# Where the projection of an attention starts, how its last units score, and where small tables and many small loads stand

### Which function is being tuned?

```python
# first attention, x is (2, 512, 1024)
q, k, v = x @ Wq.T + bq, x @ Wk.T + bk, x @ Wv.T + bv        # 32 heads of 32
att = softmax(where(causal, q @ k.T / sqrt(32), -inf)); out = (att @ v) @ Wo.T + bo
# second attention, 16 heads of 16
def rope(x, pos):
    ang = pos[..., None] * inv                                # 8 frequencies
    x1, x2 = x[..., :8], x[..., 8:]
    return concatenate([x1 * cos(ang) - x2 * sin(ang), x2 * cos(ang) + x1 * sin(ang)])
q, k = rope(q, pos), rope(k, pos)
p = softmax(where(mask, q @ k.T / 4, -1e30)); o = p @ v
```

### Which lines change?

1. The plan gets a sixteenth step (the last K product in three pieces) and runs ten steps ahead: the first ten steps of the first group's plan stand alone at the start, and slot n of group g does step n+10 of its own plan, or, from slot 6 on, step n-6 of the next group's. So the last group has plan work in its first three units and five lone ones.
2. Lone units make their scores two heads at a time. In all units VectorE reduces two heads, takes out a turned V if there is one, and then reduces the other two.
3. The rotary tables are made on VectorE and ScalarE during the first ten steps of the first attention, not in a block between the phases.
4. The rotated q and k are written twice each, interleaved, so that the second attention loads a group's operands with four loads of 128 rows instead of 25.

```diff
+        alone = not ended and s >= alone_from
         if not ended:
             inputs_ready(g, s)
-            score_products(pe, A, Q, g, s, range(H4))
+            if not alone:
+                score_products(pe, A, Q, g, s, range(H4))
         for pair in range(2):
+            if alone:
+                score_products(pe, A, Q, g, s, PAIRS[pair])
             beside(2 * s + pair)
...
         if not ended:
-            dve.wait_ge(A.scores_ready, g * UNITS + s + 1)
-            extrema(dve, A, C, s, range(H4), scale)
-        beside(2 * s)
+            peaks(s, 0)
+            if not alone:
+                beside(2 * s, "turn")
+                peaks(s, 1)
+                beside(2 * s, "product")
...
-PIECES = (2, 2, 3, 2, 2, 2)
+PIECES = (2, 2, 3, 2, 2, 3)
...
+LEAD = len(PLAN) // 2 + 2
...
+        def ahead(g, step):
+
+            at = step + LEAD
+            return (g, at) if at < len(PLAN) else (g + 1, at - len(PLAN))
...
-                for step in range(len(PLAN)):
-                    beside(0, 0, step)
+                for step in range(LEAD):
+                    beside(0, 0, step, PLAN[step][0])
+                    if PLAN[step][0] == "turn":
+                        rope_angles(dve, rope, pos_loaded, rope_order, rope_reduced)
...
+                    if PLAN[step][:2] == ("product", 1) and PLAN[step + 1][:2] == ("product", 2):
+                        rope_waves(act, rope, rope_reduced, rope_done)
...
-                        dve.tensor_tensor(qk_pad[j][:, :, 0:8], rot[:, :, 0, :], rot_cross[:, :, 0, :],
-                                          ALU.subtract)
-                        dve.tensor_tensor(qk_pad[j][:, :, 8:16], rot[:, :, 1, :], rot_cross[:, :, 1, :],
-                                          ALU.add).then_inc(E["rotated"], 1)
+                        for half, op in ((0, ALU.subtract), (1, ALU.add)):
+                            ins = dve.tensor_tensor(
+                                qk_twice[j][:, :, half],
+                                rot[:, :, half, :].unsqueeze(3).broadcast_to((P, 32, 8, 2)),
+                                rot_cross[:, :, half, :].unsqueeze(3).broadcast_to((P, 32, 8, 2)), op)
+                        ins.then_inc(E["rotated"], 1)
...
-                    hi, lo = scratch["qk_hi"], scratch["qk_lo"]
-                    for dst, parts, c in ((q.q, (hi, lo), g), (q.kh, (hi, hi), g + 4), (q.kl, (lo, lo), g + 4)):
-                        for head in range(H4):
-                            for n, src in enumerate(parts):
-                                at = 32 * head + 16 * n
-                                sp.dma_start(dst[at:at + 16, :].bitcast(F32), src[c, 32 * head:32 * head + 16]
-                                             ).then_inc(loaded[r], 16)
+                    both = scratch["qk"][:, g].rearrange("n (f two) t -> two f n t", two=2)[0]
+                    for dst, src in ((q.q, both), (q.kh, scratch["qk"][0, g + 4]), (q.kl, scratch["qk"][1, g + 4])):
+                        sp.dma_start(dst[:, :].bitcast(F32), src).then_inc(loaded[r], 16)
```

More of the change, by code:

```diff
@@ L191, in score_products @@
                              stop=(term == len(Q.terms) - 1), skip_group_check=True)
-    last.then_inc(A.scores_ready, 1)
+    last.then_inc(A.scores_ready, len(heads) // 2)
 def turn_pair(pe, A, C, g, u, pair):
@@ L255, with fused_tensor @@
 PAIRS = ((0, 1), (2, 3))
-def fused_tensor(pe, A, Q, before, C, g, ended=False, beside=nothing, inputs_ready=nothing, values_ready=nothing):
+def fused_tensor(pe, A, Q, before, C, g, ended=False, alone_from=UNITS, beside=nothing, inputs_ready=nothing,
+                 values_ready=nothing):
     for s in range(PV_LAG if ended else UNITS):
         late = None if ended and s >= T_LAG else behind(g, s, T_LAG)
+        alone = not ended and s >= alone_from
         if not ended:
             inputs_ready(g, s)
-            score_products(pe, A, Q, g, s, range(H4))
+            if not alone:
+                score_products(pe, A, Q, g, s, range(H4))
         for pair in range(2):
+            if alone:
+                score_products(pe, A, Q, g, s, PAIRS[pair])
             beside(2 * s + pair)
@@ L295, in fused_scalar, with fused_vector @@
             lift(act.copy, A, *at, H4 - 1, act)
-def fused_vector(dve, A, C, g, r, scale, out_hi, out_lo, out_free, ended=False, beside=nothing):
+def fused_vector(dve, A, C, g, r, scale, out_hi, out_lo, out_free, ended=False, alone_from=UNITS,
+                 beside=nothing):
     def inverses(s, pair):
@@ L303, in inverses, with peaks @@
         dve.reciprocal(A.inverse[:, s % RING, heads], A.sums[:, s % RING, heads]).then_inc(A.inverse_ready, 1)
+    def peaks(s, pair):
+        dve.wait_ge(A.scores_ready, g * 2 * UNITS + 2 * s + pair + 1)
+        extrema(dve, A, C, s, PAIRS[pair], scale)
     for s in range(PV_LAG if ended else UNITS):
         late = None if ended and s >= T_LAG else behind(g, s, T_LAG)
+        alone = not ended and s >= alone_from
         if not ended:
-            dve.wait_ge(A.scores_ready, g * UNITS + s + 1)
-            extrema(dve, A, C, s, range(H4), scale)
-        beside(2 * s)
+            peaks(s, 0)
[3 more added lines that the diff above has]
+                beside(2 * s, "product")
         if late:
@@ L313, in fused_vector @@
                 lift(dve.tensor_copy, A, *late, j, dve)
-        if not ended:
+        if alone:
+            inverses(s, 0)
+            peaks(s, 1)
+        elif not ended:
             inverses(s, 0)
@@ L323, in fused_vector @@
                               ALU.subtract).then_inc(A.out_lo, 1)
-        if not ended:
+        if not ended and not alone:
             inverses(s, 1)
@@ L327, in fused_vector @@
             lift(dve.tensor_copy, A, *late, 2, dve)
-        beside(2 * s + 1)
+        if alone:
+            inverses(s, 1)
+        beside(2 * s + 1, "turn")
+        beside(2 * s + 1, "product")
 def fused_norm(pool, A, g, u):
@@ L445, in constants, with rope_buffers, rope_angles, rope_waves @@
     return C
-PIECES = (2, 2, 3, 2, 2, 2)
+class Rope:
+    pass
+def rope_buffers(sb):
+    R = Rope()
+    R.nf = 8
+    R.cos, R.sin = sb("cos", [P, NT, R.nf], F32), sb("sin", [P, NT, R.nf], F32)
+    R.pos_i, R.pos = sb("pos_i", [P, NT], I32), sb("pos", [P, NT], F32)
+    R.angle, R.turns = sb("angle", [P, NT, R.nf], F32), sb("turns", [P, NT, R.nf], F32)
+    return R
+def rope_angles(dve, R, loaded, order, reduced):
+    inv = (np.float32(1.0) / np.float32(10000.0) ** (np.arange(R.nf, dtype=np.float32) / np.float32(R.nf))
+           ).astype(np.float32)
+    turn_parts = (6.28125, 0.0019350051879882812, 3.0199157e-07)
+    magic = 12582912.0
+    ang, k = R.angle, R.turns
+    chain = Chain(dve, order, 0)
+    dve.wait_ge(loaded, 16)
+    chain(dve.tensor_copy(R.pos[:, :], R.pos_i[:, :]))
+    for f in range(R.nf):
+        chain(dve.tensor_scalar(ang[:, :, f], R.pos[:, :], float(inv[f]), None, ALU.mult))
+    for table, quarter in ((R.cos, 0.25), (R.sin, 0.0)):
+        chain(dve.tensor_scalar(k[:, :, :], ang[:, :, :], float(1 / (2 * np.pi)), quarter, ALU.mult, ALU.add))
+        chain(dve.tensor_scalar(k[:, :, :], k[:, :, :], magic, None, ALU.add))
+        chain(dve.tensor_scalar(k[:, :, :], k[:, :, :], magic, None, ALU.subtract))
+        src = ang
+        for part in turn_parts:
+            chain(dve.scalar_tensor_tensor(table[:, :, :], k[:, :, :], -part, src[:, :, :], ALU.mult, ALU.add))
+            src = table
+        chain(dve.tensor_scalar(table[:, :, :], table[:, :, :], float(2 * np.pi) * quarter, None, ALU.add))
+        chain(dve.tensor_scalar(table[:, :, :], table[:, :, :], 3.1415925, -3.1415925, ALU.min, ALU.max))
+    dve.sem_inc(reduced, 1)
+def rope_waves(act, R, reduced, done):
+    act.wait_ge(reduced, 1)
+    for t in (R.cos, R.sin):
+        act.activation(t[:, :, :], t[:, :, :], ACT.Sin).then_inc(done, 1)
+PIECES = (2, 2, 3, 2, 2, 3)
 def projection_plan():
@@ L466, with self_attention @@
 PLAN = projection_plan()
+LEAD = len(PLAN) // 2 + 2
 OF_PRODUCT = (2, 0, 1)
-SPLIT_STEP = tuple(PLAN.index(("product", 3 + n, PIECES[3 + n] - 1, PIECES[3 + n])) + 1 for n in range(3))
-def self_attention(nc, mem, sem, C, X, scratch):
+SPLIT_STEP = tuple(PLAN.index(("product", 3 + n, PIECES[3 + n] - 1, PIECES[3 + n])) for n in range(3))
+def self_attention(nc, mem, sem, C, X, scratch, rope):
     scale = (D // 32) ** -0.5
@@ L509, in self_attention @@
         sp_waits_met = sem("sa_sp_waits_met")
+        pos_loaded, rope_order = sem("pos_loaded"), sem("rope_order")
+        rope_reduced, rope_done = sem("rope_reduced"), sem("rope_done")
         LAST = SELF_GROUPS - 1
@@ L515, in staged, with has_next @@
             return vt[:, at * SEQ:(at + 1) * SEQ]
-        def has_next(g, ahead):
-            return not isinstance(g, int) or g + ahead <= LAST
+        def has_next(g, more):
+            return not isinstance(g, int) or g + more <= LAST
+        def ahead(g, step):
+            at = step + LEAD
```

(68 more changed lines are left out.)

### What does the profiler show before the change?

The page is one execution under the profiler, slowest core; times in us unless marked ns, Lnnn a source line. Parts: engine busy times, 40 slices in busy tenths (PEclk is TensorE's granted clock), DMA queues, the critical chain, the costliest instruction groups (busy, mean ns, idle before and its releaser), DMA issues. The chain is left out here.

```text
span 1746.9 us, 25973 instructions
## 1 busy us (share of the span) xinstructions
PE 1477.4 (85%) x8930; PEld 1124.0 (64%) x8930; DVE 1028.9 (59%) x2252; ACT 657.6 (38%) x1560; POOL 393.8 (23%) x513
## 2 busy tenths in 40 slices
PE   6999989999973899729885797854999999999994
PEld 4677767777752677625553665634777777777773
DVE  2355545555563456417885758566666666666657
ACT  3355445455452111116663554543222222222212
POOL 1354444445352244303330001100000000000004
PEclk9999989999985899758997798976999999999997
DMA  4101101110003665241307111004221222222207
GB/s 169 37 2 62 62 20 45 61 61 2 26 26 111 213 179 156 85 127 53 97 17 273 40 24 49 25 24 145 68 66 61 72 72 72 72 72 72 60 1 193
DMA packets 74332, 134.06 MB, mean 77 GB/s; under 512 B 8662, under 2 KB 47592, under 8 KB 73448
## 3 DMA queue, kind: packets, MB, share of 16 engines
q1 hardware_dynamic: 72488, 124.16, 21.7%
q0 software_dynamic: 1728, 8.39, 2.5%
HBM read 94.78 MB, written 33.55 MB: 73 GB/s over the span
## 5 line engine op out<-in xcount | busy, mean ns | idle before, releaser
L1882 PE MATMUL ffn_GU<-x2h,ffn_hi 128*128 128x512 f32 x704 | 277.6, 394 | 3.6 <-issue 3.6
L1882 PE MATMUL ffn_GU<-x2l,ffn_hi 128*128 128x512 f32 x704 | 275.1, 391 | 0.0
L338 POOL TENSOR_TENSOR sa_probs<-sa_probs,sa_inverse 128x128 f32<-128x128 f32 (+3 forms) x256 | 179.7, 732 | 248.4 <-DVE sa_inverse L303 248.4
L588 PE MATMUL sa_projected<-xh,wh 128*128 128x512 f32 x384 | 165.7, 432 | 27.7 <-DVE xl L698 12.1
L1991 ACT ACTIVATE ffn_gate<-ffn_GU,ffn_scales 128x512 f32<-128x512 f32 x44 | 30.3, 689 | 345.7 <-PE ffn_GU L1882 345.7
L240 ACT ACTIVATE sa_probs<-sa_S,sa_shift 128x128 f32<-128x128 f32 (+3 forms) x256 | 131.9, 524 | 71.1 <-DVE sa_shift L250 66.3
L588 PE MATMUL sa_projected<-xh,wl 128*128 128x512 f32 x384 | 157.5, 410 | 0.0
L231 DVE COPY sa_probs_t<-sa_T 128x128 f32<-128x128 f32 (+2 forms) x192 | 88.0, 485 | 117.3 <-PE sa_T L206 116.6
L588 PE MATMUL sa_projected<-xl,wh 128*128 128x512 f32 x384 | 157.0, 409 | 0.0
L1898 PE MATMUL Y<-ffn_hi,ffn_hh 128*128 128x512 f32 x352 | 144.3, 410 | 11.5 <-DVE ffn_raw L2112 3.9
L1882 PEld LDWEIGHTS ffn_GU<-x2h,ffn_hi 128*128 128x128 f32 x704 | 132.7, 188 | 31.9 <-issue 3.9
(11 more groups left out here) (245 smaller groups left out, 2887.2 us busy)
## 6 DMA issues: line engine op xcount, KB each, us to landing
ffn_raw<-in_ffn SPq DMA_DIRECT2D x66, 512.0 KB, 3.7
wraw<-in_wqkv SPq DMA_DIRECT2D x24, 512.5 KB, 5.7
scratch_o_hi<-oh SPq DMA_DIRECT2D x8, 512.0 KB, 2.7
scratch_o_lo<-ol SPq DMA_DIRECT2D x8, 512.0 KB, 3.9
woraw<-in_wo SPq DMA_DIRECT2D x8, 512.0 KB, 5.2
oh_t<-scratch_o_hi SPq DMA_DIRECT2D x8, 512.0 KB, 4.7
ol_t<-scratch_o_lo SPq DMA_DIRECT2D x8, 512.0 KB, 6.1
x_t<-in_x SPq DMA_DIRECT2D x8, 512.0 KB, 6.4
```

Source lines behind the costliest of these rows:

```text
L338: last = pool.tensor_tensor(p, p, A.inverse[:, u % RING, j:j + 1].broadcast_to((P, n)), ALU.mult)
L588: last = pe.matmul(bank[:, :], w[:, m, c, :], x[:, c, at], start=(k == 0), stop=(k == len(terms) - 1), skip_group_check=True)
L1882: last = pe.matmul(bank, w[s][m][:, c * P:(c + 1) * P], x[:, c, at], start=(n == 0), stop=(n == len(terms) - 1))
```

### What were the times without the change?

| what | value |
|---|---|
| time, median of three | 1747.4 us |
| the profiled execution's own time, and its span | 1748.65 us, 1746.9 us |
| mean granted clock of TensorE over the span | 0.911 |
| TensorE busy | 1477.4 us (85%) |
| VectorE, ScalarE, GpSimd busy | 1028.9, 657.6, 393.8 us |
| first attention: projection alone, then groups 0 to 6 with a projection beside, then group 7 | 11.9 to 58.8, to 492, to 539 us |
| reading step, second attention: first matmul at | 561.3, 783.0 us |

### What was expected?

TensorE was taken to pace the first attention's seven groups, and a VectorE, ScalarE and GpSimd chain the eighth. Terms -6 -2 -2 -8.7 +1 -5 +1 summed to -22 us, 1725.5 us; predicted 1725, range 1713 to 1736.

### Did it help?

Change in run time: -2.5%.

The changed kernel takes 1701.14 us (median, 1700.29 to 1704.4) where the kernel before takes 1745.49 us: a ratio of 0.9752, 95% interval 0.9722 to 0.9783.

The account below looks back on a forecast made before the run.

Parts of the forecast that it names:

- The step that failed: First attention, seven groups between front and last group: they do the same work, with perhaps 2 us to gain in all.
- VectorE's order: Seven interleaved groups: VectorE takes the turned values out two reductions earlier, which may be worth 2 us in all.
- The one way to the other side: Interleaved groups: shifted steps make each take 65.5 instead of 61.9 us, adding 25 us, 1751 us; slower by over 0.3%: 0.02.
- The lead itself: First attention: 16.4 us leave the front, about +10 come back in the last group's first three units; net -6 us.
- Scoring the lone units in pairs: Last group of the first attention: scoring the five lone units in pairs lets reductions start sooner, -2 us.
- Taking the block of the tables out from between the phases: Between two phases, 544.41 to 553.11, with TensorE idle: the rotary tables' block falls away, 8.7 us.
- the tables' work in the front: Front of the first attention: the tables' work sits on engines that wait for TensorE, costing at most 1 us.
- Four loads in the place of 25: Start of the second attention: four loads take about 2 us to issue and land an estimated 5 us earlier.
- Writing each rotated value twice: Tail of the reading phase: VectorE's doubled writes of rotated values cost +1 us.

Follow-up runs that it names:

- Two other kernels: The changed kernel with VectorE's old order, lone units in pairs, 1702.04 us; and the kernel before with only the sixteenth slot filled, units in fours, 1726.72 us.

### Why the prediction had the sign and half the size

**The main cause: in the kernel before, a slot without projection work cost the interleaved groups between 16 and 25 of the 31 us that they gave back, and the change fills it.** In the kernel before, 15 steps of projection were spread over the 16 slots of a group. In the sixteenth, TensorE transposed one pair of heads and then waited 1.4 to 1.5 us, once in each of seven groups, for VectorE to copy that pair out before it could transpose the next. Behind three of these waits the projection ran at half clock, 0.63 us a matmul and not 0.39. With the last product cut in three pieces, and no other part of the change, the kernel before went from 1744.7 to 1726.7 us and its seven groups became 16.1 us shorter. With an empty slot put back into the changed kernel the time rose from 1701.1 to 1728.6 us, the groups became 25.0 us longer, the wait came back seven times (12.1 us), and the same matmuls took 13.6 us more.

**The step that failed: the seven interleaved groups were said to do the same work as before, with 2 us to gain from VectorE's order.** They took 433.3 us before and 402.3 us after, so 31 us were there. The prediction read 407.7 us of TensorE busy in 433.2 as an engine that sets the pace and has nothing to give. But 25.5 us of idle time were in the same row, and the granted clock of 0.97 in it meant matmuls that ran slower behind some of the waits: after the change 20.7 us of that idle time were gone, and the same matmuls took 10.4 us less. The wait of 1.48 us at the end of a group was in the timeline before the change, and the empty slot was known from the plan; the two were not put together. The diff's least conspicuous number, a 2 that became a 3, was not priced at all. The one way to the other side that the prediction named, the shifted steps making each of these groups 3.6 us longer, came out the other way: they became 4.4 us shorter.

**What else the groups gained.** Filling the slot alone took 16.1 us off the groups, so 14.9 us of the 31.0 come with the lead or VectorE's order. With all steps ahead of the first score, and the rest of the change in place, the groups took 409.0 us, 6.7 us more than with the lead. More than half of that is one place, the border between the loop's two trips: the two units there take 5.4 us more than their like when all steps stand ahead, and 1.6 us more with the lead. The order alone is no cause: with the lead and the filled slot in place, putting VectorE's old order back changed neither the groups (402.2 us) nor the time (1702.0 us). Whether it is worth something without the lead (the difference of 417.2 and 409.0 us suggests it) is only argued from two kernels that also differ in the tables, the loads and the pairs; but the unit with a group's first turn of V takes 6.3 us in the one and 5.6 in the other, in six of the seven groups, and none of those three parts works there. The shares do not add up one by one: the empty slot costs 16 us without the lead and 25 us with it.

**The lead itself was priced about right.** 16.4 us were to leave the front, and 15.0 did; what is missing are eight matmuls at half clock, 0.63 us each, from 24.3 us on, which the changed kernel with its lone units back in fours did not have in its trace (there the first score comes at 42.0 us and not 43.9). The work comes back in the last group's first three units; they last 19.7 us in the changed kernel (446.15 to 465.89) and 12.3 us before (492.16 to 504.48), so +7.4, where +10 had been put. What made the last group longer than forecast are its other five units, 42.3 us where the kernel before takes 35.3.

**Scoring the lone units in pairs was forecast as -2 us and costs some 7 us.** With the lone units back in fours, and VectorE's order in them with it, the changed kernel took 1693.8 us and not 1701.1, and the part from their first score to the last store 32.4 us and not 42.3. The forecast saw that a reduction can start after half of the scores. It did not see that the second half then queues on TensorE behind transposes that wait for other engines: VectorE and ScalarE waited for it, ScalarE 3.9 us at the longest. TensorE ran at a clock of 0.60 in that part and of 0.89 with fours. Two other kernels had the same 281 matmuls there at a clock of 0.74 and 0.75 and took 39.0 us in pairs and 34.5 us in fours, so some 4.5 us, as an estimate, are not the clock; whether the pairs drew the clock down or the two only met was not separated.

**Tables, loads and the doubled writes.** Taking the block of the tables out from between the phases gave 8.8 us where 8.7 was forecast; the tables' work in the front delayed no matmul: TensorE's waits there, from 20 us to the tenth step's end, are the same in both traces (2.6 us for ScalarE, 1.0 us for VectorE). Four loads in the place of 25 brought the first score of the second attention 5.9 us closer to the last store of the reading phase, where 5 was forecast. Writing each rotated value twice was put at +1 us in the tail; the reading phase became 3.8 us longer, and TensorE's waits for these writes went from 11.6 to 15.8 us in it. So it has a price in every tile and not in the tail alone: in six of the eight tiles VectorE's two writes end 3.4 us after their start and not 2.9. This is read from the two traces, no run isolates it.

### What carries over to other kernels?

An engine that is 94% busy is not done: ask for the idle time in the row, what ends it, and whether it comes once in each group, because such a wait is sometimes paid again by the clock behind it. When work is spread over slots beside other work, look for the slot that has none: here, cutting one product finer to fill it gave 18 us, and VectorE's new order nothing that could be measured in the changed kernel. And before scores are split into halves, look at what stands between the halves on the engine that makes them.

### What did the runs show of the hardware?

A wait of 1.5 us of TensorE, in a stretch where it was otherwise busy, was followed by about 3 us at the lower of its two clock levels: in the kernel before, the projection behind the wait that ended at 429.51 took 0.63 us a matmul until 433.7, and 0.39 from 434.1 on. Not every such wait had that effect: behind the one of 1.49 us that ended at 117.42 the matmuls took 0.39 to 0.40 us. Windows of the kernel before, behind the wait at 429.51, then after it, and behind the wait at 117.42; the granted clock stands third from the end:

```profile
430.95:433.68 2.73, 2.73 (x10) 2.16 (x7) 1.11 (x8) 1.65 (x9) 2.73 (x4) 0.50 0.00 0
434.30:440.00 5.70, 5.70 (x50) 4.48 (x49) 1.72 (x5) 0.27 (x1) 3.54 (x5) 1.00 0.01 3
119.00:122.00 3.00, 3.00 (x16) 2.41 (x15) 1.10 (x8) 1.51 (x9) 3.00 (x4) 1.00 0.04 8
```

The matmuls were slow behind the waits at 305.79 and 367.60 too, and not behind the one of 1.39 us at 177.73. The Trainium skill, "TensorE: Matmul & The Clock Gate", Part 1, says that a gate passes full or half of TensorE's clock pulses by how busy the engine has been recently. The granted clock of 0.50 and 1.00 in these rows agrees with that; the fall behind so short a wait was not expected here, and no run shows what decides it.
